# A transformer decoder layer with an expert layer: patch ends counted in one pass, decay matrix by an exponential, PV over four column quarters in one run

**Trace summary.** One profiled execution on the slowest core, in us unless ns is written; L12 is line 12 of the kernel. 1 busy time (PEld: TensorE's weight loads), 2 busy tenths in 40 slices (PEclk: granted clock), 3 DMA queues, 4 the chain that ended last, 5 costly groups with the idle time before them and its releaser, 6 DMA issues.

```text
span 330.0 us, 7371 instructions
## 1 busy us (share of the span) xinstructions
PE 292.1 (89%) x2397; PEld 221.0 (67%) x2401; DVE 257.2 (78%) x681; ACT 202.7 (61%) x532; POOL 154.6 (47%) x232
## 2 busy tenths in 40 slices
PE   3976889999999999999988865767999999999992
PEld 3545556766667666767666521224899999999992
DVE  1797879999999999999886558784597788778860
ACT  2362456666676666766555356640879877977860
POOL 5560535566555675556543300004534854665143
PEclk9997999999999999999999989799999999999999
DMA  7999301012210121110101010001168777977222
GB/s 226 270 284 374 93 18 55 11 51 56 59 56 17 39 56 56 57 55 18 47 28 30 29 44 2 0 1 38 50 201 238 208 247 199 262 181 269 38 28 28
DMA packets 23447, 33.18 MB, mean 101 GB/s; under 512 B 2440, under 2 KB 18572, under 8 KB 23308
## 3 DMA queue, kind: packets, MB, share of 16 engines
q1 hardware_dynamic: 20572, 29.08, 28.9%
q0 software_dynamic: 2848, 3.75, 6.4%
HBM read 27.26 MB, written 5.56 MB: 99 GB/s over the span
## 4 chain that ended last, share of the span: by engine, by line
PE 75%; DVE 15%; issue 4%; POOL 2%; DMA 2%; ACT 1%; POOLq 1%; DVEq 0%
PE mm L808 7%; PE mm L875 7%; PE tp L722 5%; PE mm L1049 4%; PE sc_all L1035 4%; PE sc_all L1037 4%; PE sc_all L1036 4%; PE sc_all L781 4%; PE mm L1050 4%; PE mm L1051 4%; PE sc_all L821 4%; PE mm L855 4%; PE mm L846 3%; PE mm L884 3%; DVE hits L1375 3%
## 5 line engine op out<-in xcount | busy, mean ns | idle before, releaser
L509 POOL DMA_INDIRECT out<-yo,idx x16 | 33.2, 2078 | 41.0 <-DVE yo L1468 38.9
L427 POOL TENSOR_SCALAR spread<-mv 112x1 f32<-112x1 f32 x48 | 14.6, 304 | 63.3 <-DVE mv L1132 61.4
L493 POOL DMA_INDIRECT xg<-rows,idx x16 | 19.9, 1241 | 42.4 <-DVE idx L1437 36.7
L1049 PE MATMUL mm<-w_hi,h_hi 128*112 128x256 f32 x128 | 36.5, 285 | 0.0
L1050 PE MATMUL mm<-w_lo,h_hi 128*112 128x256 f32 x128 | 35.8, 279 | 0.0
L1051 PE MATMUL mm<-w_hi,h_lo 128*112 128x256 f32 x128 | 35.8, 279 | 0.0
L1035 PE MATMUL sc_all<-x_hi,w_hi 128*128 128x224 f32 x128 | 35.1, 275 | 0.4 <-DVE x_lo L1447 0.4
L1036 PE MATMUL sc_all<-x_lo,w_hi 128*128 128x224 f32 x128 | 35.1, 275 | 0.0
L1037 PE MATMUL sc_all<-x_hi,w_lo 128*128 128x224 f32 x128 | 35.1, 274 | 0.0
L1222 DVE TENSOR_TENSOR sm<-sc_all,tab 112x896 f32<-112x896 f32 x32 | 33.5, 1082 | 0.9 <-PE sc_all L821 0.8
L1460 DVE TENSOR_TENSOR h_lo<-h_raw,h_hi 128x448 fp32r<-128x448 f32 x32 | 20.0, 625 | 17.7 <-ACT h_hi L697 17.6
(11 more groups left out here) (194 smaller groups left out, 796.8 us busy)
## 6 DMA issues: line engine op xcount, KB each, us to landing
w1s<-w SPq DMA_DIRECT2D x8, 1024.0 KB, 6.8
w2s<-w SPq DMA_DIRECT2D x8, 1024.0 KB, 5.6
cx<-ctx_patches SPq DMA_DIRECT2D x16, 224.0 KB, 2.9
rows<-xr SPq DMA_DIRECT2D x16, 115.5 KB, 1.9
out<-xs SPq DMA_DIRECT2D x16, 112.0 KB, 2.5
xs<-x SPq DMA_DIRECT2D x3, 448.0 KB, 8.2
b2r<-b SPq DMA_DIRECT2D x1, 896.0 KB, 11.9
wqkv<-wqkvT SPq DMA_DIRECT2D x1, 768.0 KB, 4.8
```

Of the source, the lines that this page charges most:

```text
L509: pool.indirect_dma_start(out_rows, bass.IndirectOffsetOnAxis(ap=idx[:, h, e:e + 1], axis=0), yo[:, e % EU, h, :], None, compute_op=ALU.ad ...
L1049: pe.matmul(got, h_hi[:, c, t], w2_hi[:, s, c, :], start=(c == 0), stop=False)
```

**Timings so far.**

| stretch, us | PE busy | DVE busy | ACT busy | POOL busy | granted TensorE clock |
|---|---|---|---|---|---|
| 0 to 20 | 13.12 | 10.91 | 6.52 | 10.46 | 1.00 |
| 20 to 35 (fill, start of slot 1) | 11.39 | 12.82 | 6.28 | 4.37 | 0.89 |
| 50 to 100 (full slots) | 49.64 | 46.22 | 34.17 | 30.36 | 1.00 |
| 100 to 150 (full slots) | 49.59 | 46.52 | 33.82 | 30.80 | 1.00 |
| 200 to 215 (search) | 9.63 | 11.57 | 9.55 | 0.00 | 0.89 |
| 225 to 330 (experts) | 97.13 | 72.91 | 73.19 | 53.10 | 0.99 |

**Computes.**

```
x = x + linear_attention(layernorm(x))          # rope, phi = elu + 1; y = (causal q k^T) v / den; y @ Wo.T
# cross layer, on layernorm(x) and the patches ctx [16, 375, 512]
h        = rmsnorm(ln(x), g_res) @ W_in.T + b_in
h_patch  = rmsnorm(ctx, g_init)[..., :256]
bidx     = cumsum(patch_lens, 1) - 1             # where patches end
boundary = zeros(B, 112); boundary[b, bidx] = 1
s[t]     = exp(-dt) * s[t-1] + exp(-1e-3) * h_patch[t]     # dt is one constant
plug     = clip(cumsum(boundary, 1) - 1, 0, ...)
x = x + h + s[plug]
# experts, on layernorm(x) = xf [1792, 256]
p = softmax(xf @ Ws + bs).T;  vals, routes = top_k(p, 224)
out = gelu(xf[routes] @ W1 + b1) @ W2 + b2;  x.at[routes].add(out * vals)
```

**Change tried.**

- Patch ends of all 16 sequences are counted at once in the fill: each end is split into token // 16 and token % 16, both as one-hot rows, and one product (three chunks) gives the counts of all sequences; four steps of VectorE and a one-column product turn them into the running count for every token. That goes to DRAM (`ends_d`) and comes back on all 112 partitions.
- In each slot VectorE makes the age of each patch row from that count and the token number (two operations), ScalarE turns it into a power by an exponential and scales it (two activations). The products with `depool` and the ones, the sign and the scan are gone from the slots.
- PV is one run over all four column quarters (`all_values`), after both halves of the mask; in the full slots it stands behind `context_rows`. The draining slots keep the halves.
- Search: VectorE counts with "less than", and one product takes all seven counts, after a product of constants that waits for nothing counted. The compare for the token lists comes in two halves, with the products of each half behind it.
- Experts: the first half of the gathered rows has a semaphore of its own; the hidden layer starts with `x_hi` and waits for `x_lo` ahead of the third set of products; the output bias is scaled ahead, so that one operation on VectorE follows the product.

```
...
+is_high = sb("is_high", [PC, PCH, B, TA], BF16)
+is_low = sb("is_low", [PC, PCH, B, RD], BF16)
...
+    sp.wait_ge(ends_ready, 1)
+    sp.dma_start(ends_d, ends_at[:]).then_inc(st_ends, 16)
+    sp.wait_ge(st_ends, 16)
+    sp.dma_start(ends[:].rearrange("p b t -> p (b t)"), bcast(ends_d.rearrange("a r -> (a r)"), T)).then_inc(ld_ends, 16)
     for s in range(EU):
...
-    def copy_dep(k, j):
-        p = j % 2
+    def decay_rows(k, j):
+
         if has(k - 1):
-            act.wait_ge(dep_full, k)
+            act.wait_ge(age_ready, k)
+            act.activation(fade[:], age[:, (j + 1) % 2, :], ACT.Exp, scale=-DT, bias=const("log_gain")[0:T]).then_inc(fade_ready, 1)
+            act.wait_ge(fade_ready, k)
             act.wait_ge(cxr_ready, k)
-            act.activation(dep[0:T, (j + 1) % 2, :], tp[1][0:T, 0:T], ACT.Copy, scale=cxr[:, (j + 3) % STEP:(j + 3) % STEP + 1]).then_inc(dep_ready, 1)
-
-    def sign_ends(k, j):
-        p = j % 2
-        if has(k):
-            act.wait_ge(ends_full, k + 1)
-            act.activation(is_end[:], tp[0][0:T, 0:T], ACT.Sign).then_inc(ends_read, 1)
+            need(act, xa_full, k - 1)
+            act.activation(dep[0:T, (j + 1) % 2, :], fade[:], ACT.Copy, scale=cxr[:, (j + 3) % STEP:(j + 3) % STEP + 1]).then_inc(dep_ready, 1)
...
-            if not (isinstance(k, int) and k == 1):
-                need(pe, ends_read, k)
+            if isinstance(k, int) and k == 1:
+                pe.wait_ge(ends_ready, 1)
             flip(tp[0], xn[:, 0, (j + 2) % STEP], KD).then_inc(t1_full, 1)
...
-    def decay_rows(k, j):
-        if has(k - 1):
-            need(pe, plug_ready, k)
-            need(pe, kT_ready, at_most_all(k + 1))
-            need(pe, x2nT_ready, k - 2)
-            pe.matmul(tp[1][0:T, 0:T], const("depool"), plug[:, (j + 1) % 2, :], start=True, stop=True).then_inc(dep_full, 1)
-
-    def patch_marks(k, j):
-        if has(k):
-            need(pe, hit_ready, k + 1)
-            need(pe, xnT_ready, at_most_all(k + 3))
-            need(pe, x1nT_ready, k - 1)
-            for c in range(PCH):
-                last = pe.matmul(tp[0][0:T, 0:T], ones_b[0:PC, 0:T], hit[:, j, c, :], start=(c == 0), stop=(c == PCH - 1))
-            last.then_inc(ends_full, 1)
+    def count_patch_ends():
+
+        pe.wait_ge(xnT_ready, 3)
+        pe.wait_ge(hit_ready, 1)
+        for c in range(PCH):
+            last = pe.matmul(tp[0][0:T, 0:B * RD], is_high[:, c].rearrange("p b a -> p (b a)"),
+                             is_low[:, c].rearrange("p b r -> p (b r)"), start=(c == 0), stop=(c == PCH - 1))
+        last.then_inc(ends_full, 1)
+
+    def ends_in_front():
+
+        pe.wait_ge(row_ready, 1)
+        pe.matmul(tp[0][0:T, B * RD:B * RD + 1], before_ab[:], ends_row[:, RD - 1:RD], start=True, stop=True).then_inc(offset_full, 1)
     def project_qk(k, j):
         if has(k + 2):
...
                 last.then_inc(pv_full, 1)
+
+    def all_values(k, j):
+        if has(k):
+            need(pe, rope_done, at_most_all(k + 3))
+            need(pe, sm_ready, k * 2 + 2)
+            for c in range(2):
+                for e in range(2):
+                    for q in range(4):
+                        h = c * 8 + q * 2 + e
+                        last = pe.matmul(mm[0][32 * q:32 * q + 32, c * T:(c + 1) * T], vp[:, j, h].rearrange("t f d -> t (f d)"),
+                                         sm[:, j % 2, q, c * 2 + e, :], start=(e == 0), stop=(e == 1))
+            last.then_inc(pv_full, 1)
...
+        count_patch_ends()
         key_sum(0, 0, 1)
-        values(0, 0, 0)
-        values(0, 0, 1)
+        ends_in_front()
+        all_values(0, 0)
...
-            values(k, j, 0)
-            values(k, j, 1)
-            pe.wait_ge(x1nT_ready, 1)
-            patch_marks(0, 0)
-            pe.wait_ge(ends_read, 1)
-            patch_marks(1, 1)
-            decay_rows(k, j)
+            all_values(k, j)
             context_rows(k, j)
...
-        decay_rows(k, j)
-        patch_marks(k, j)
...
-        values(k, j, 0)
-        values(k, j, 1)
         context_rows(k, j)
+        all_values(k, j)
...
-            got = mm[r % 2]
+            got = mm[(n * ROUNDS + r) % 2]
+            need(pe, gain_ready, n * ROUNDS + r - 1)
+            pe.matmul(got[:, 0:CAND], same_b[:], own_share[:], start=True, stop=False)
+            pe.wait_ge(count_a_ready, n * ROUNDS + r + 1)
             pe.wait_ge(count_ready, n * ROUNDS + r + 1)
-            pe.matmul(got[:, 0:DV], same_b[:], count[:], start=True, stop=True)
-            pe.matmul(got[:, DV:CAND], same_b[:], half_t[:], start=True, stop=False, skip_group_check=True)
-            pe.wait_ge(count_a_ready, n * ROUNDS + r + 1)
-            pe.matmul(got[:, DV:CAND], minus_half_b[:], count_a[:], start=False, stop=True, skip_group_check=True).then_inc(count_full, 1)
+            pe.matmul(got[:, 0:CAND], same_b[:], count[:], start=False, stop=True).then_inc(count_full, 1)
             keep_clock(4)
...
+        if b % (B // 2) == 0:
+            pe.wait_ge(tok_ready, b // (B // 2) + 1)
         own = slice(b * E, (b + 1) * E)
...
-    keep_clock(20)
+    keep_clock(16)
...
-        pe.wait_ge(ld_xg[s], (e - s) * (32 // EU) + 32)
-        for c in range(KD):
-            for h in range(2):
+        for h in range(2):
+            pe.wait_ge(ld_xg[s][h], (e - s) * (16 // EU) + 16)
+            for c in range(KD):
                 last = pe.transpose(tp[s][:, (c * 2 + h) * T:(c * 2 + h + 1) * T], xg[:, s, h, c * 128:(c + 1) * 128], ident[0:T, 0:T])
         last.then_inc(xt_full, 1)
         if isinstance(e, int) and e == 0:
-            keep_clock(4)
+            keep_clock(1)
...
     def hidden(e, s):
-        pe.wait_ge(x_lo_ready, e + 1)
+        pe.wait_ge(x_hi_ready, e + 1)
         for c in range(FC):
             if c % (FC // 2) == 0:
                 pe.wait_ge(w1_lo_ready, e * 2 + c // (FC // 2) + 1)
@@ -1033,15 +1040,18 @@
             for d in range(KD):
                 t = slice(d * CAP, (d + 1) * CAP)
                 pe.matmul(got, w1_hi[:, s, d, f], x_hi[:, s, t], start=(d == 0), stop=False)
-                pe.matmul(got, w1_hi[:, s, d, f], x_lo[:, s, t], start=False, stop=False)
-                last = pe.matmul(got, w1_lo[:, s, d, f], x_hi[:, s, t], start=False, stop=(d == KD - 1))
+                pe.matmul(got, w1_lo[:, s, d, f], x_hi[:, s, t], start=False, stop=False)
+            if c == 0:
+                pe.wait_ge(x_lo_ready, e + 1)
+            for d in range(KD):
+                last = pe.matmul(got, w1_hi[:, s, d, f], x_lo[:, s, d * CAP:(d + 1) * CAP], start=False, stop=(d == KD - 1))
             if c % 2 == 1:
                 last.then_inc(h_full, 1)
...
-    def hits_of(b, j):
-
-        dve.tensor_tensor(hit[:, j], const("iota_t").rearrange("p (c t) -> p c t", c=1).to_broadcast([PC, PCH, T]),
-                          place[:, 2].rearrange("p (b c) -> p b c", c=PCH)[:, b, :].rearrange("p (c a) -> p c a", a=1).to_broadcast([PC, PCH, T]),
-                          ALU.is_equal).then_inc(hit_ready, 1)
+    def ends_of_patches():
+
+        link(dve.tensor_scalar(end_slot[:].rearrange("p (c b) -> p c b", c=PCH), place[:, 2].rearrange("p (b c) -> p c b", c=PCH), FAR, -FAR, ALU.min, ALU.max))
+        dve.tensor_scalar(end_high[:], end_slot[:], 4, None, ALU.arith_shift_right)
+        dve.tensor_scalar(end_low[:], end_slot[:], RD - 1, None, ALU.bitwise_and).then_inc(digits_ready, 1)
+        dve.wait_ge(digits_ready, 1)
+
+        def one_hot(dst, digit_of, n):
+            return dve.tensor_tensor(dst.rearrange("p c b n -> p (c b) n"), digit_of[:].rearrange("p (m n) -> p m n", n=1).to_broadcast([PC, PCH * B, n]),
+                                     const("iota_r")[:, 0:n].rearrange("p (m n) -> p m n", m=1).to_broadcast([PC, PCH * B, n]), ALU.is_equal)
+
+        one_hot(is_high[:], end_high, TA)
+        one_hot(is_low[:], end_low, RD).then_inc(hit_ready, 1)
+        dve.tensor_copy(before_ab[:], const("before_a"))
+
+    def ends_in_rows():
+
+        dve.wait_ge(ends_full, 1)
+        dve.tensor_tensor(own_hits[:], tp[0][0:T, 0:B * RD].rearrange("p (b r) -> p b r", b=B),
+                          const("own_b").rearrange("p (b r) -> p b r", r=1).to_broadcast([T, B, RD]), ALU.mult).then_inc(own_hits_ready, 1)
+        dve.wait_ge(own_hits_ready, 1)
+        dve.tensor_reduce(hit_count[:], own_hits[:].rearrange("p b r -> p r b"), AX.X, ALU.add).then_inc(hit_count_ready, 1)
+        dve.wait_ge(hit_count_ready, 1)
+        dve.tensor_scalar(is_end[:], hit_count[:], 1.0, None, ALU.min).then_inc(is_end_ready, 1)
+        dve.wait_ge(is_end_ready, 1)
+        dve.tensor_tensor_scan(ends_row[:], const("ones")[0:T, 0:RD], is_end[:], 0.0, ALU.mult, ALU.add).then_inc(row_ready, 1)
+
+    def ends_before_tokens():
+
+        dve.wait_ge(row_ready, 1)
+        dve.wait_ge(offset_full, 1)
```

(130 more changed lines are left out.)

10 lines of the change are left out of this document (4 added, 6 removed).

**Predicted.** It took two nearly full engines, PE and DVE, to set each 10.05 us slot, with DVE's ring limiting the gain. From 331.78 us: -4.8 - 1.5 + 2.0 - 2.9 = -7.2, so 324.6 us; range 319.5 to 328.5 us.

**After the run.** Run time went down by 0.61%.

| | median, us | range, us | ratio to before (95% interval) |
|---|---|---|---|
| before | 332.16 | 331.24 to 335.54 | |
| changed | 331.23 | 327.38 to 333.14 | 0.9939 (0.9911 to 0.9967) |

The change makes the kernel 0.6% faster (the ratio compares means of executions; the medians lie only 0.9 us apart), where 324.6 us (2.2%) were forecast. The profiled execution of the changed kernel took 331.97 us with a span of 330.1 us: the 330.0 us span of before was not shortened. So the two traces show one execution in which the gain is wholly gone. Other executions of the same changed kernel kept more of it: the three with a mean granted clock of 0.970 took 327.4 to 327.8 us, the two with 0.961 took 328.1 and 328.3 us, and the fifteen with 0.948 to 0.951 took 330.5 to 332.1 us (one 333.1).

The account below looks back on a forecast made before the run.

Parts of the forecast that it names:

- the scenario for a slower kernel: Start and loop: counts land late, longer DVE chain lowers the clock, costing 6 us; slots stay 10 us; about 334 us; slower: 0.06.
- The slots were to lose 0.4 us each: Attention loop, full slots 2 to 13: 0.4 us less per slot, as PE then waits for DVE; -4.8 us over twelve.
- VectorE's ring: Attention slot: rotation, GpSimd's sum, ScalarE's exponential, phi, denominator, x1 statistics, x1 norm, rotation; loses only hit compare (0.50 us) and scan-lag difference.
- The lag operation: VectorE in each slot: a plain operation of about 0.27 us in place of the 0.38 us scan.
- Four quarters at once: PV in the attention slots: four column quarters together shorten it from 1.40 to about 0.75 us.
- The draining slots were to give 1.5 us: Three slots after the full ones: -1.5 us, three times the 0.58 us that PE loses, cut a little.
- The start was to cost 2.0 us net: Fill before the full slots: about +1.8 us for small operations and one-hot compares, +1.3 us count chain, slot 1 returning 1 us.
- the count steps: Fill, ahead of the key product: a four-step count chain adding 1.3 us.
- Ten search rounds: Search behind the loop: one product fewer behind the counts in each round, 0.12 us each, -1.2 us.
- Half compares of the token lists: Behind the search: list products start at half of the 1.15 us compare, -0.45 us.
- the early start of the first expert: Experts: the first one starts at x_hi and on half-gathered rows, -0.9 us.
- the merged last operation: End of the last expert: the 0.36 us multiply is saved.

**Why the prediction was wrong.**

The forecast was 324.6 us, a gain of 7.2 us; the ratio 0.9939 is a gain of 2.0 us, and 331.23 us lies outside 319.5 to 328.5. The main cause of the outcome: the full slots gained what was forecast (4.89 us from the scores of slot 2 to those of slot 13), 2.5 us of it were paid in the fill, and TensorE's granted clock then fell to 0.50 where it had not before, in the first draining slot (2.8 us) and under the first expert (1.6 us). With constant products in PE's waits and more of them ahead of the experts the same kernel took 328.08 us for 331.23, in all four executions (327.94 to 328.73), and both stretches ran at a granted clock of 1.00. The changed kernel itself took 327.4 to 327.8 us in its three executions with the highest mean clock. So the falls cost 3 to 4 us. The other part of the miss, 2.6 us, is in terms that were mis-sized: without those two falls the stretches below add up to a gain of 4.6 us, which makes about 327.6 us, inside the range.

- **The clock stood only in the scenario for a slower kernel ("the longer DVE chain lets the clock fall"), and the sum had no term for it.** This is the step that failed. The traces had the warning: in the kernel before the clock was already 0.50 at 29 to 30 us, behind a PE wait of 3.6 us in the fill, and slot 14 had PE waits of 0.33 and 0.53 us with a clock still at 1.00. The change added a third wait ahead of those two, 0.82 us for VectorE's x1 sum, and in the profiled execution the clock fell right behind all three. The Trainium skill, page "TensorE: Matmul & The Clock Gate", section "Part 1: The HAM clock gate (the "warmup" mystery)", says that the gate goes by how busy the engine has lately been and is free-running, so that one kernel meets it at different points from run to run. The runs agree in that executions of the changed kernel differ: those with a mean clock of 0.970 took 327.4 to 327.8 us and those at 0.948 to 0.951 mostly 330.5 to 332.1 us. Which waits bring a fall stays open, and so does how far the change causes them. With PV put back in halves, and with the one PV run ahead of the context product, slot 14 had the same three waits (0.71 to 0.72, 0.32 to 0.33 and 0.53 to 0.54 us) and no fall, and it took 8.24 us. Neither of these two kernels, which have the changed kernel's constant products ahead of the experts, had a fall there. With products added in the draining slots alone the fall ahead of the experts came at 221 to 224 us, where it delayed nothing.
- **The slots were to lose 0.4 us each, because VectorE's ring holds them.** The size was right (10.07 to 9.63 us), the reason half right and the number in part luck. It takes more than PV: with PV over four quarters behind the context product as the only change in the old kernel, a slot took 10.04 us, with the hit compare in VectorE's ring. It takes more than the rest, too: with PV put back in halves ahead of the context product in the changed kernel, a slot took 10.03 us. And the order alone is enough to lose it: with the one PV run ahead of the context product, 10.07 us. So at least two rings of nearly the same length met here, and the gain needs PV's place as well as the work that left VectorE and PE. What sets the changed kernel's slots is another: scores, two mask operations, phi, the age, ScalarE's copies, the q/k projection. The prediction read one ring and took it to be the only one. PV in two halves behind the context product was not run, so it is not shown that the four quarters add anything to the order. The lag operation was counted at 0.27 us and took 0.43 to 0.49 us in the full slots.
- **Four quarters at once were to take PV from 1.40 to about 0.75 us.** It took 0.96 us. The Trainium skill, page "TensorEngine Tiling (Array Packing)", section "Key Properties", says that tiles can load weights and multiply in parallel; the trace agrees that they overlap, by a factor of 1.46 for twice as many quarters.
- **The draining slots were to give 1.5 us.** Mis-sized. With the clock held, the stretch from the scores of slot 13 to those of slot 15 took 15.1 to 15.2 us for 15.81, a gain of 0.6 to 0.7 us, and from there to the search nothing was gained (18.9 us for 18.8). The removed products (0.58 us a slot) stood in front of the scores, and there PE now waits for the x1 sum.
- **The start was to cost 2.0 us net.** 2.46 us. The masks began 1.0 us later rather than 1.8, the count steps took 1.4 us for the 1.3 forecast, and slot 1 gave back the forecast 1.0 us. The remaining 1.0 us is mostly the clock: the output projection at 34.7 us took 1.72 us for 0.88. With the clock held until 44 us by constant products the sum was no lower, as it then fell at 45 us. The start is also uneven: the same fill of the old kernel brought the scores of slot 2 at 48.9 us in one profiled execution and at 48.1 us in another.
- **Ten search rounds were to save 0.12 us each.** None did: a round takes 2.04 us in the changed kernel and 2.03 us before. VectorE's four counts are the last input that the chain names, but ScalarE's three end 0.13 us later, and the product that was saved ran while PE waited for them. The rows of one round in the changed kernel, ACT and then PE:

```profile
199.47 0.19 ACT L674 ACTIVATION_READ_ACCUMULATOR hits<-high,cand 128x1 bf16 x1
```
```profile
199.71 0.18 PE L992 MATMUL mm<-count,same_b 128*128 128x7 bf16 x1 [0.97 <-ACT hits L674]
```

- **Half compares of the token lists were to save 0.45 us, the early start of the first expert 0.9 us, the merged last operation 0.36 us.** 0.33 us, 0.85 us and 0.34 us. In the profiled execution the expert's 0.85 us was spent again at once: its first layer took 7.60 us for 6.01 before, at a clock of 0.50.

**What to carry to other kernels.**

An engine that is over 95% busy is not the only thing that holds a slot: add up every ring that closes over a slot, with the waits as they will be after the change, and expect that one part of a change can pay nothing until the others are in: here neither PV alone nor everything but PV shortened a slot. Take work off TensorE only with an eye on the stretch behind it: where its waits grow, in a fill or a drain, price a fall of the granted clock at the length of the products that follow, and try constant products in the waits, but not so many that the next real product waits for them. One trace does not show that they held the clock; count over many executions. When two engines feed one product, look at the end of both, not at the one that the chain names.

**What the runs showed of the hardware.**

- The lag operation (112 x 112 elements, bf16 source) took 0.43 to 0.49 us in the twelve full slots and 0.27 to 0.28 us in the fill and in the two draining slots. The compare that it replaced, of the same size and with an fp32 source, took 0.27 us everywhere. Neither the source's type nor the register in its address explains it: in four of the full slots the address is fixed, as in the fill, and it took 0.47 to 0.48 us. What does stays open.
- Falls of the clock came at different places in kernels whose code there is the same. In the fill without added products it fell at 26 to 28 us in every trace of a kernel with the new fill, and in two of these five again at 44 to 45 us; with constant products in the fill only the fall at 44 us was left. Ahead of and under the first expert, with the changed kernel's own constants, it fell at 231 us, at 221 us, or not at all.
- What a fall costs depends on what it lands on. On work that the chain waits for it cost up to 2.8 us. Under the constant products ahead of the experts it cost about 0.1 us (6.76 us from the index products to the first expert; 6.70 us with no fall, in the kernel with PV in halves). With four more constant products behind the index products and three more behind the row transposes, and a fall as well, the same stretch took 7.44 us.
